# Tokenizer, bias tables and attention merged into one block of the instruction streams

**Trace summary.** The page is one execution under the profiler, slowest core; times in us unless marked ns, Lnnn a source line. Parts: engine busy times, 40 slices in busy tenths (PEclk is TensorE's granted clock), DMA queues, the critical chain, the costliest instruction groups (busy, mean ns, idle before and its releaser), DMA issues. The chain is left out here.

```text
span 4319.7 us, 88954 instructions
## 1 busy us (share of the span) xinstructions
PE 4215.6 (98%) x30940; PEld 4014.3 (93%) x30940; DVE 2305.5 (53%) x7006; ACT 2107.0 (49%) x6826; POOL 1149.3 (27%) x1562
## 2 busy tenths in 40 slices
PE   6969999999999999999999999999899999999999
PEld 6958999999999999999999999999899999999999
DVE  4125545655655665765664665566454444444444
ACT  0015655555555465566565555556244444444443
POOL 1002222232232232223223223223123223323322
PEclk9979999999999999999999999999899999999999
DMA  7732212112112012112112111112101111110110
GB/s 229 222 88 68 48 42 44 35 40 49 33 38 56 20 48 48 25 47 53 27 38 57 30 38 40 35 47 44 44 27 29 31 30 27 30 30 26 30 31 18
DMA packets 250112, 209.64 MB, mean 49 GB/s; under 512 B 58602, under 2 KB 235667, under 8 KB 249504
## 3 DMA queue, kind: packets, MB, share of 16 engines
q1 hardware_dynamic: 234110, 189.47, 18.3%
q10 hardware_dynamic: 14272, 9.64, 0.7%
q0 software_dynamic: 1312, 5.04, 0.4%
HBM read 135.53 MB, written 68.52 MB: 47 GB/s over the span
## 5 line engine op out<-in xcount | busy, mean ns | idle before, releaser
L1123 POOL TENSOR_TENSOR arena<-arena 98x392 f32<-98x392 f32 x768 | 646.0, 841 | 1959.1 <-DVE arena L1195 1959.1
L1028 ACT ACTIVATE arena<-banks,arena 98x196 f32<-98x196 f32 x1536 | 637.7, 420 | 642.5 <-DVE arena L1190 638.7
L897 PE MATMUL banks<-arena 96*98 96x196 f32 x3072 | 662.6, 338 | 1.8 <-DMA arena<-bias_rows 1.6
L928 PE MATMUL banks<-arena 98*96 98x196 f32 x3072 | 636.1, 330 | 0.9 <-DVE arena L1200 0.9
L1190 DVE TENSOR_REDUCE arena<-banks 98x2 f32<-98x392 f32 x768 | 425.5, 554 | 276.4 <-PE banks L897 274.4
L897 PEld LDWEIGHTS banks<-arena 96*98 96x98 f32 x3072 | 454.8, 164 | 50.2 <-issue 3.3
L928 PEld LDWEIGHTS banks<-arena 98*96 98x96 f32 x3072 | 440.8, 163 | 5.7 <-DVE arena L1200 1.4
L1200 DVE COPY arena<-banks 98x392 f32<-98x392 f32 x768 | 426.8, 556 | 2.3 <-PE banks L906 2.3
L906 PE MATMUL banks<-sb_ident,arena 98*98 98x98 f32 x3072 | 386.0, 247 | 4.3 <-POOL arena L1123 3.8
L1177 DVE COPY arena<-banks 64x196 f32<-64x196 f32 x384 | 135.5, 353 | 464.3 <-PE banks L885 463.7
L906 PEld LDWEIGHTS banks<-sb_ident,arena 98*98 98x98 f32 x3072 | 325.1, 127 | 37.1 <-POOL arena L1123 6.3
(11 more groups left out here) (254 smaller groups left out, 8961.7 us busy)
## 6 DMA issues: line engine op xcount, KB each, us to landing
arena<-in_xI SPq DMA_DIRECT2D x72, 384.0 KB, 4.5
bias_rows<-arena SPq DMA_DIRECT2D x32, 588.0 KB, 4.0
arena<-bias_rows SPq DMA_DIRECT2D x256, 73.5 KB, 2.6
sum_rows<-arena SPq DMA_DIRECT2D x256, 73.5 KB, 2.5
arena<-sum_rows SPq DMA_DIRECT2D x128, 147.0 KB, 2.5
arena<-h_attended SPq DMA_DIRECT2D x128, 147.0 KB
arena<-h_by_class SPq DMA_DIRECT2D x224, 72.0 KB
h_attended<-arena SPq DMA_DIRECT2D x64, 147.0 KB
```

The source lines that it names most:

```text
L897: t = mm(psum[0:TC, L0 + k % 2, c * NT:(c + 1) * NT], qx[0:KQ, h, c * TC:(c + 1) * TC], kx[0:KQ, h, :], start=True, stop=True)
L928: t = mm(psum[0:KQ, bank_of(pair_use(u)), (k % 2) * NT:(k % 2 + 1) * NT], vx[0:TC, kc, k % H1, :], pT[0:TC, k % 2, kc, :], start=(kc == 0) ...
L1028: e = nc.scalar.activation(prob[0:TC, k % 3, c, :], psum[0:TC, L0 + k % 2, c * NT:(c + 1) * NT], ACT.Exp, bias=nmax[0:TC, k % 3, c:c + 1], ...
L1123: tt(pr, pr, prec[0:TC, k % 3].rearrange("p (c o) -> p c o", o=1).broadcast_to([TC, 2, NT]), ALU.mult).then_inc(prob_ok, 1)
```

**Old kernel.**

| | us |
|---|---|
| time before, median of 3 | 4324.06 (4322.66 to 4325.1) |
| the profiled execution's own time | 4321.5 |
| its span | 4319.7 |
| PE busy | 4215.6 (98%) |
| DVE busy | 2305.5 (53%) |
| ACT busy | 2107.0 (49%) |
| POOL busy | 1149.3 (27%) |

**Computes.**

```python
offsets = [(0, 0), (HP, 0), (0, HP), (HP, HP)]
concat = jnp.concatenate([images] + [_crop_shift_pad(images, oh, ow) for oh, ow in offsets], axis=-1)
...
h = x @ W + b                      # tokens: 64 x 196 rows of 192
...
qkv = (layernorm(h) @ qkv_w.T)     # 12 heads of 64
r_p_k = tab_kv[iv] + tab_kh[ih]
attn = softmax(q @ k.T * scale + einsum('bhqd,qkd->bhqk', q, r_p_k) * scale)
out = attn @ v + einsum('bhqk,qkd->bhqd', attn, tab_vv[iv] + tab_vh[ih])
h = h + out @ proj_w.T + proj_b
h = h + ffn(layernorm(h))          # a routed mixer and a feed-forward part
```

**Modification.** The three blocks become one. The token stage's streams are now functions that take a callback `between(n)`, called after item n of the 108, and the attention's engines pass one that puts other work there: the rows of the first group are loaded from item 32 on (on ScalarE's queue, two transfers an item), the tables are made from item 34, the statistics and the norm from item 46, the transposes from item 62 and the bias products from item 74, one in two items. The corner items come right after the first two octets. The loops over octets are written out. The tokens' weights are loaded in six pieces by slice of the contraction, with the first inputs between them, and summed piece by piece; edge and corner sums are spread over the first 26 items, four operations an item. The loads of the attention weights wait until the edge sums are made. The tables and the first group's transposes and bias products rotate over three banks where they had four to eight. Places in the arena move so that all of it fits at once.

```diff
+    tok_psum, tok_done, w_ready = sem("tok_psum"), sem("tok_done"), sem("w_ready")
     mid_part, edge_part, corner_part = sem("mid_part"), sem("edge_part"), sem("corner_part")
-    classes_seen = sem("classes_seen")
...
-
-    def octet():
-        return [("mid", k, 128) for k in range(NIN)] + [(c, 0, 96) for c in CLS[1:5]]
...
-    NCH = len(octet())
-    corners = [(c, 0, nimg) for c in CLS[5:]]
+
+    def middles(o):
+        return [("mid", k, 128, o) for k in range(NIN)]
+
+    def edges(o):
+        return [(c, 0, 96, o) for c in CLS[1:5]]
+    items = middles(0) + middles(1) + edges(0) + edges(1) + [(c, 0, nimg, 0) for c in CLS[5:]]
+    EARLY = len(items)
+    for o in range(2, OCT):
+        items += middles(o) + edges(o)
+    first = {c: [i[0] for i in items].index(c) for c in CLS}
 
     def x_src(cls, k, o):
         if cls == "mid":
...
+    def stored(eng, upto):
+
+        for s in range(RING):
+            eng.wait_ge(h_stored[s], 16 * len(range(s, upto, RING)))
+
+    def sync(sp, between):
+        def weights(t):
+            sp.dma_start(wall[:, :, t], io["tokW"][:, :, t]).then_inc(w_loaded[t], 16)
+
+        def load(n):
+            cls, k, m, o = items[n]
+            if n >= RING:
+                sp.wait_ge(tok_psum, n - RING + 1)
+            sp.dma_start(xin[n % RING][:, :, 0:m], x_src(cls, k, o)).then_inc(x_loaded[n % RING], 16)
+        weights(0)
+        load(0)
+        weights(1)
+        weights(2)
+        load(1)
+        weights(3)
+        weights(4)
+        load(2)
+        weights(5)
+        sp.dma_start(bias, io["tokb"].partition_broadcast(128)).then_inc(bias_loaded, 16)
+        for n in range(3, len(items)):
+            load(n)
+            between(n)
+
+    def tensor(pe, between):
+        for n, (cls, k, m, o) in enumerate(items):
+            if n == first["top"]:
+                pe.wait_ge(w_ready, 1)
+            if n == first["tl"]:
+                pe.wait_ge(w_ready, 2)
+            pe.wait_ge(x_loaded[n % RING], 16 * (n // RING + 1))
+            if n >= RING:
+                pe.wait_ge(tok_done, n - RING + 1)
+            for t in range(KT):
+                if n == 0:
+                    pe.wait_ge(mid_part, 4 * (t + 1))
+                mm = nc.tensor.matmul(psum[0:m, n % RING, 0:D], xin[n % RING][:, t, 0:m], wcls[cls][:, t, :],
+                                      start=(t == 0), stop=(t == KT - 1))
+            mm.then_inc(tok_psum, 1)
+            between(n)
+        pe.wait_ge(tok_done, len(items))
+
+    def vector(dve, between):
+        v = nc.vector
+
+        def class_sums(classes, partial):
+
+            n = 0
...
+                dve.wait_ge(partial, n)
             dve.sem_inc(w_ready, 1)
...
+        for t in range(KT):
+            dve.wait_ge(w_loaded[t], 16)
+            for n in range(1, 5):
+                if n > 1:
+                    dve.wait_ge(mid_part, 4 * t + n - 1)
+                v.tensor_tensor(wcls["mid"][:, t], wall[:, 0, t] if n == 1 else wcls["mid"][:, t], wall[:, n, t],
+                                ALU.add).then_inc(mid_part, 1)
+        dve.wait_ge(mid_part, 4 * KT)
+        dve.wait_ge(bias_loaded, 16)
+        edge_sums, corner_sums = class_sums(CLS[1:5], edge_part), class_sums(CLS[5:], corner_part)
+        for n, (cls, k, m, o) in enumerate(items):
+            for _ in range(4):
+                if n < first["top"]:
+                    next(edge_sums, None)
+                elif n < first["tl"]:
+                    next(corner_sums, None)
+            if n == first["top"] - 1:
+                for _ in edge_sums:
+                    pass
+            if n == first["tl"] - 1:
+                for _ in corner_sums:
+                    pass
+            dve.wait_ge(tok_psum, n + 1)
+            if n >= RING:
+                dve.wait_ge(h_stored[n % RING], 16 * (n // RING))
+            v.tensor_tensor(hout[n % RING][0:m], psum[0:m, n % RING, 0:D], bias[0:m], ALU.add).then_inc(tok_done, 1)
+            between(n)
+
+    def scalar(act, between):
+        for n, (cls, k, m, o) in enumerate(items):
+            act.wait_ge(tok_done, n + 1)
+            act.dma_start(h_dst(cls, k, o, m), hout[n % RING][0:m]).then_inc(h_stored[n % RING], 16)
+            between(n)
+    return Tokens(sync, tensor, vector, scalar, tok_psum, h_stored, stored, w_ready)
...
+        a = arena[:, off[0]:off[0] + cols]
+        off[0] += cols
+        return a
+    heads, tables = take(H1 * D), take(2 * TAB)
+    g1row, pv_sb = take(D), take(H1 * D)[0:2 * TAB]
...
-def attention_weights(nc, ctx, io, w, arena, psum, pv_rows, aw_loaded, hA, h_in, nimg):
+Tables = namedtuple("Tables", "JOBS SCALES tensor scalar vector_scale vector_table vector_class tk_done tv_done pv_stored")
+
+
+def attention_weights(nc, ctx, io, w, arena, psum, pv_rows, aw_loaded):
 
     sem = lambda n: ctx.enter_context(nc.semaphore(n))
     built, tk_psum, tk_done = sem("aw_built"), sem("tabk_psum"), sem("tabk_done")
     tv_psum, tv_done, pv_stored = sem("tabv_psum"), sem("tabv_done"), sem("pv_stored")
     wq_d, proj_d, tabk, tabv, pv_sb, g1row = weight_sources(arena)
-    xTs, xP, hin = group_rows(arena)
-
...
-                for h in range(H1):
-                    bank = f * 2 + h // 6
-                    mm = nc.tensor.matmul(psum[:, bank, (h % 6) * 2 * TAB:(h % 6 + 1) * 2 * TAB],
-                                          wq_d[:, h * D + a:h * D + a + 128], tabk, start=True, stop=True)
+        if n >= 3 + KEYS:
+            pe.wait_ge(tv_done, n - KEYS - 2)
+        elif n >= 3:
+            pe.wait_ge(tk_done, 2 * (n - 2))
+        if n < KEYS:
+            a = 64 * (n // 2)
+            for h in range(6):
+                c = (6 * (n % 2) + h) * D + a
+                mm = nc.tensor.matmul(psum[:, bank(n), h * 2 * TAB:(h + 1) * 2 * TAB], wq_d[:, c:c + 128], tabk,
...
-                nc.tensor.matmul(psum[0:2 * TAB, bank, 0:2 * D], tabv, proj_d[:, n * 2 * D:(n + 1) * 2 * D],
-                                 start=True, stop=True).then_inc(tv_psum, 1)
-
-        @block.scalar
-        def _(act):
-            for n in range(6):
-                act.wait_ge(tv_psum, n + 1)
...
+    def vector_table(dve, n):
+
+        v = nc.vector
+        f, hs = n // 2, "ab"[n % 2]
+        rows = slice(64 * f, 128)
+        dve.wait_ge(tk_psum, n + 1)
+        src = psum[rows, bank(n), 0:HG * 2 * TAB].rearrange("p (h s i) -> p s i h", h=HG, s=2)
+        for side in range(2):
+            v.tensor_scalar(w[f"tw_{hs}{f}"][rows, side], src[:, side], scale, None, ALU.mult).then_inc(tk_done, 1)
+
+    def vector_class(dve):
+
+        v = nc.vector
+        dve.wait_ge(tk_done, 8)
+        for f in range(2):
+            rows, m = slice(64 * f, 128), 128 - 64 * f
+            for hs in "ab":
+                class_row, other = (w[f"tw_{hs}{f}"][rows, side, 0:1, :].broadcast_to([m, SLOT, HG]) for side in range(2))
+                v.tensor_tensor(w[f"tz_{hs}{f}"][rows], class_row, other, ALU.add).then_inc(tk_done, 1)
+        dve.wait_ge(tk_done, 12)
+        dve.wait_ge(built, 8)
+    return Tables(KEYS + VALUES, 4, tensor, scalar, vector_scale, vector_table, vector_class, tk_done, tv_done, pv_stored)
+
+
...
-        if kind in ("in", "kb") and g == 0 or kind in ("vb", "out") and g == NG - 1:
+        if kind in ("in", "kb") and g == 0:
+            return X0 + n % 3
+        if kind in ("vb", "out") and g == NG - 1:
             return n % 8
         return X0
+
+    H_AT, T_AT, LN_AT, X_AT, K_AT = 32, 34, 46, 62, 74
 
     with nc.Block() as block:
...
+            def between(n):
+
+                t, left = divmod(n - K_AT - 13, 8)
+                if left == 0 and 0 <= t < 3:
+                    bias_out(0, t)
+            tok.sync(sp, between)
+            sp.wait_ge(tables.pv_stored, 16)
+            bias_out(0, 3)
+            for b in range(2):
+                bias_in(0, b)
+            tok.stored(sp, nimg // 8 * 13 + 4)
             for to, src in ((b1row, io["b1"]), (wrow, io["Wr"]), (brr, io["br"])):
                 sp.dma_start(to, src.partition_broadcast(GROUP)).then_inc(r_rows, 16)
-            for t in range(4):
-                bias_out(0, t)
-            for b in range(2):
-                bias_in(0, b)
             rows_in(1)
             for t in STEPS:
...
                 if g and i == 0:
                     after(pe, h2_ok, GROUP * (g - 1))
+                if g == 0 and i == 0:
+                    pe.wait_ge(tables.tv_done, 6)
                 if i:
                     pe.wait_ge(xT_ok, GROUP * g + i)
                 pe.wait_ge(xhat_ok, CHUNKS * g + 2 * (i + 1))
@@ -773,8 +762,10 @@
...
                     pe.wait_ge(kb_ok, JOBS * g + j)
-                if g == 0 and j >= 8:
-                    pe.wait_ge(kb_ok, j - 7)
+                if g == 0 and j >= 3:
+                    pe.wait_ge(kb_ok, j - 2)
+                if g == 0 and j == 0:
...
-            for i in range(GROUP):
-                x_in(0, i)
-            for j in range(JOBS):
```

(216 more changed lines are left out.)

33 lines of the change are left out of this document (3 added, 30 removed).

**Forecast.** TensorE sets the pace from the first projection on, unchanged, so its start decides: 20 + 214 + 9 + 4 + 24 + 3 = 274 us, plus 5 to 10 contention, near 280, about 65 earlier: 4259 us, range 4245 to 4279 (eight in ten).

**After the run.** Faster: a run takes 1.1% less time than it did.

The changed kernel takes 4273.97 us (median of 4 runs, 4272.87 to 4280.8) against 4323.36 us before: ratio 0.9893 (95% interval 0.9878 to 0.9908); the medians lie 49.4 us apart. The profiled execution took 4280.8 us, the slowest of the four; its span is 4278.8 us.

A forecast was written before the change was run, and what follows sets the result against it.

The forecast's parts named there:

- barrier and idle: Ahead of the first group's transposes: TensorE's 24.84 us of barrier and idle there was to go.
- The start: Token stage's beginning: weights and three inputs, 4.1 MB, load in about 16 us; first item ends near 20 us.
- TensorE's own work: Until the first projection: 107 items 214 us, tables about 9, transposes 4, bias products 24.
- Corner sums: Among the token items: 16 sums left in one run hold TensorE some 3 us.
- Contention: Token stage: 5 MB of attention weights and small row-load packets on a DMA 0.76 busy add 5 to 10 us.
- 280 for the first projection: Start of the first projection: 274 us summed plus contention, near 280 us, about 65 us earlier.
- The way to the other side: Token items: row loads delay token stores, attention weights delay inputs, TensorE starves at half clock; 4335 us; slower 0.03.
- The 4335 us: Whole kernel's time if TensorE starves and runs at half clock over most of the 108 items.
- 4259 forecast: Whole kernel's predicted time in us; faster by over 0.2% was given 0.95.

**Why the prediction was right in its range, and which of its terms missed.**

**The main cause.** In the traces all of the gain arises ahead of the first projection (the first product of attention proper), which starts at 302.25 us in place of 344.66, while the time from there to the end stays (3976.6 and 3975.0 us). It has two parts. With one block and the early start but nothing interleaved, the kernel took 4294.02 us against 4322.27 before: 28 us. Putting rows, tables, norm, transposes and bias products among the token items brought some 20 more, down to 4273.97.

**What the first part was.** The traces of the kernel before and of the one without interleaving split it: the first projection comes 25.0 us earlier, as the token products end 4.9 us earlier (254.1 and 259.0), the wait of 2.91 us ahead of the table products is gone, the first of these take 2.6 us less (7.88 and 10.47), and the idle ahead of the transposes falls from 24.84 to 10.21 us. The prediction took those 24.84 us for barrier and idle, and did not say what made them. The largest piece was one store: the second block ended only when the value table's 62 rows were stored, which took 14.9 us. Splitting that store into 48 and 14 rows in the kernel before, with the blocks left as they were, gave 4309.97 against 4321.39 us, 11.4 us. In one block nothing waits for that store until the first projection. The early start and the lost barriers were not separated by runs of their own.

**The start, right.** Predicted: the first item ends near 20 us, as the token weights no longer share the DMA engines with the attention weights. The products of its last piece start at 17.97 us. With the attention weights' loads put back at the start they came at 38.12 us, and the kernel took 4278.77 us.

**TensorE's own work, right in total.** The sum gave 214 us for 107 token items, 9 for the tables, 4 for the transposes and 24 for the bias products: 251 us behind the first item. With the weights spread, the store split and the corner sums earlier, the first projection started at 271.81 us, with one wait of 2.52 us and a first item that ended near 18.6: 271.8 - 2.5 - 18.6 = 250.7. That it agrees so closely is partly luck, as the terms were off both ways: in that trace 107 items at their full pace of 1.95 us are 208.7 us, the tables added 12.3, the transposes 3.0 and the bias products 22.3, and short gaps make up the rest.

**Corner sums, undersized.** 3 us predicted, a wait of 5.10 measured, and the granted clock was 0.69 for the first 5.5 us behind it, so that the nine items there took 19.6 us in place of 17.8. Starting the sums at item 12 took the wait away, and the kernel took 4268.94 us, 5.0 less.

**Contention, the term that missed most.** Predicted were 5 to 10 us, from a DMA 0.76 busy in the token stage, which leaves room for 5 MB if it has time. It had none: GpSimd issued everything in a burst from 41.9 us, the DMA engines were full from 49.3 to 60 us (309 GB/s), one input load issued at 45.4 us took 21.0 us to land, and TensorE lost 18.6 us over 10 items. Of these 12.5 were waits (0.42, 2.24, 9.03 and 0.79 us) and the rest products at the lower clock: the granted clock was 0.65 in the products after the wait of 2.24 us and 0.50, the level of 1.2 GHz, through the wait of 9.03 and up to 75 us. With the same bytes issued one transfer in two items, from the second item to about the fortieth, one wait of 2.52 us and some 3 us of short gaps were left. What counted was the spare share of the moment and not the mean.

**The slow store, missing from the sum.** It took 14.9 us in the trace of the kernel before, at 39 GB/s and 0.11 of the DMA engines' time, between the table products and the transposes; the prediction read that stretch as barrier and idle only. Laid among the token items it delayed the edge-chunk input loads (15.5 us to landing) and the token stores (12.7), and TensorE, waiting for three input loads in turn, lost 9.6 us. VectorE stood 10.59 us for one of those stores, which stopped nothing else. With the store split the loads and stores land in 4.0 and 3.7 us and the kernel takes 4266.30 us, 7.7 less.

**The account.** 271.8 - 2.5 + 18.6 + 5.1 + 9.6 = 302.6, and the trace has 302.25. The closeness is partly luck too, as it leaves out the slower items behind the corner wait and short gaps that differ from run to run. The prediction had 280 for the first projection, so the kernel gained 49 us and not 65; 4273.97 us lay in the upper part of the range of 4245 to 4279. Against the 5 to 10 us allowed for contention and the 3 for the corner sums the three disturbances cost 33 us in the trace. The way to the other side that it feared had one part right: the attention weights did hold up the inputs (18.6 us). The other part, that the row loads hold up the token stores and so TensorE, did not happen: the stores were late behind the value table's store, with that store split and the row loads left as they were they landed in 3.7 us, and TensorE's waits there were for inputs. The 4335 us would have taken some 76 more than the 4259 forecast.

The 62-row store had 0.11 of sixteen engines' time, the share of about two, and the split one 0.53 over the 5.1 us in which it ran. On what decides how many engines a transfer uses, the Trainium skill ("DMA: Bandwidth & Descriptors", section "Why a DMA increments its semaphore by 16 and not by 1") says that it is the largest number up to 16 that divides the size of the slowest dimension on both sides: two for 62 rows, and 16 and 14 for 48 and 14 rows. The trace agrees for the 62 rows; for the split store 0.53 shows only that far more than two engines took part. SyncE's edge loads landed in 15.5 us beside ScalarE's store and in 4.0 once it was split. The same page, section "Issuing engines are not separate DMA queues", says that all queues run on the same 16 engines and interleave, and the trace agrees.

**What to carry to other kernels.**

Before work is laid among other work, its transfers should be priced one by one from the trace: here one that moved at 39 GB/s when it was alone cost most of its 14.9 us at a barrier, and in a busy stage it delayed the transfers of two queues. Issue a block of weights that is needed later in small steps tied to the progress of the stage, neither all at the start nor all when the way is free; here a stall of 18.6 us, or a start 20 us later, became one wait of 2.5 us and some 3 us of short gaps. When a wait for a load is long, the time from its issue to its landing tells whether it was issued late or moved slowly: here the loads were issued in time and took 12.7 to 17.2 us, and the cause was a transfer of another queue issued 1.2 us before the first of them. A long wait of another engine nearby, VectorE's 10.59 us for a store, need not be a link of the chain.

**What had not been expected of the hardware.**

A store of 62 rows of 9216 bytes took 14.9 us where 48 and 14 rows took 5.1. The same burst cost about the same at both places tried: 5.04 MB took 18.6 us out of the middle, or moved the start by 20. With the same bytes spread, the DMA engines held 0.91 busy and 261 GB/s for 38 us beside a TensorE that never stopped.
